# Expert-output scatters as additions onto a cleared table, in a one-core adaLN attention and top-2 expert kernel

**Profile.** How to read it: one execution, slowest core, us unless ns; L and a number is a source line. 1 busy time by engine, 2 the same in 40 slices (tenths; PEclk the granted TensorE clock), 3 DMA queues, 4 the chain that set the end, 5 groups by cost and what they waited for, 6 DMA issues and landing times.

```text
span 573.8 us, 11312 instructions
## 1 busy us (share of the span) xinstructions
PE 450.0 (78%) x3127; PEld 391.1 (68%) x3127; DVE 422.9 (74%) x1351; ACT 393.6 (69%) x956; POOL 318.8 (56%) x294
## 2 busy tenths in 40 slices
PE   4698887887878887841899999999999999995000
PEld 2467575665656656630899999999999999994000
DVE  5578675666656666445699999899999999983495
ACT  3468475564645573531699999999999999995561
POOL 0004656656565656667066666666666666886374
PEclk9799596786867796755799999999999999999555
DMA  5943111101011111111324222222222222210798
GB/s 142 303 129 104 42 35 38 44 29 44 28 45 34 38 34 38 44 47 61 77 85 125 76 80 76 77 77 78 82 80 77 75 77 71 80 48 11 275 361 242
DMA packets 56172, 50.33 MB, mean 88 GB/s; under 512 B 8442, under 2 KB 45734, under 8 KB 56113
## 3 DMA queue, kind: packets, MB, share of 16 engines
q1 hardware_dynamic: 46704, 32.22, 19.8%
q0 software_dynamic: 8640, 17.06, 8.8%
q10 hardware_dynamic: 768, 0.36, 0.2%
HBM read 27.16 MB, written 23.37 MB: 88 GB/s over the span
## 4 chain that ended last, share of the span: by engine, by line
issue 41%; PE 36%; ACT 9%; DVE 7%; DMA 2%; POOL 2%; SPq 1%; another core or an unknown queue 1%; ACTq 0%; POOLq 0%; DVEq 0%
PE bank L1176 10%; PE bank L1180 4%; ACT stage L571 4%; PE bank L1163 3%; PE bank L1165 3%; PE bank L1164 3%; PE bank L1151 2%; PE bank L1189 2%; DVE bank L960 2%; PE kv L1163 2%; PE kv L1165 2%; PE kv L1164 2%; DMA rows<-y_rows 1%; POOL routed L410 1%; ACT att L582 1%
## 5 line engine op out<-in xcount | busy, mean ns | idle before, releaser
L419 POOL DMA_INDIRECT y_rows<-hn,arena x142 | 159.4, 1123 | 101.2 <-ACT hn L589 60.6
L410 POOL DMA_INDIRECT routed<-rows,pos x128 | 138.1, 1079 | 132.1 <-DVE pos L757 97.7
L929 DVE TENSOR_TENSOR gl<-stage,gh 128x1024 fp32r<-128x1024 f32 x71 | 86.9, 1224 | 17.0 <-issue 13.6
L1176 PE MATMUL bank<-gh,W2s 128*128 128x256 f32 x568 | 81.7, 286 | 6.1 <-ACT hn L589 4.0
L1176 PEld LDWEIGHTS bank<-gh,W2s 128*128 128x128 f32 x568 | 72.5, 188 | 11.3 <-issue 11.2
L576 ACT ACTIVATE gh<-stage 128x1024 fp32r<-128x1024 f32 x71 | 75.4, 1062 | 2.3
L571 ACT ACTIVATE stage<-kv,bs 128x256 f32<-128x256 f32 x144 | 56.8, 482 | 13.2 <-PE kv L1165 13.1
L571 ACT ACTIVATE stage<-bank,bs 128x256 f32<-128x256 f32 x140 | 55.0, 476 | 14.9 <-PE bank L1165 14.9
L922 DVE CAST W2s<-W2hl 128x1024 fp32r x71 | 49.3, 695 | 6.3 <-issue 3.7
L939 DVE CAST W1s<-W1hl 128x1024 fp32r x71 | 48.7, 686 | 0.9 <-issue 0.9
L1180 PE MATMUL bank<-gl,W2s 128*128 128x256 f32 x284 | 45.7, 282 | 0.0
(11 more groups left out here) (185 smaller groups left out, 1139.1 us busy)
## 6 DMA issues: line engine op xcount, KB each, us to landing
arena<-routed SPq DMA_DIRECT2D x71, 132.0 KB
X<-in_L_attn_x SPq DMA_DIRECT2D x64, 64.0 KB, 2.1
rows<-y_rows SPq DMA_DIRECT2D x8, 512.0 KB, 7.0
stage<-y_rows SPq DMA_DIRECT2D x8, 512.0 KB, 6.5
out<-X SPq DMA_DIRECT2D x12, 256.0 KB, 6.3
y_rows<-hn,arena POOLq DMA_INDIRECT x142
W1hl<-in_L_ffn_W SPq DMA_DIRECT2D x2, 1024.0 KB, 6.8
routed<-rows,pos POOLq DMA_INDIRECT x128
```

The source lines that it names most:

```text
L410: pool.indirect_dma_start(routed, bass.IndirectOffsetOnAxis(pos[:, n % RB, k * BC + j:k * BC + j + 1], 0), rows[:, n % RB, k, j, :], None) ...
L419: pool.indirect_dma_start(y_rows, bass.IndirectOffsetOnAxis(tin[:, j.place, h, D:D + 1].bitcast(I32), 0), ysb[:, j.place % YSLOTS, h, :], ...
L929: dve.tensor_tensor(gl[:, b, :], g[:, b, :], gh[:, b, :].bitcast(F32), ALU.subtract).then_inc(S["gl_ready"], 1)
L1176: pe.matmul(y, W2s[:, b, f, i * D:(i + 1) * D], gh[:, b, f * TR:(f + 1) * TR], start=(f == 0 and i == 0), stop=False)
```

**Old kernel.**

| what | value |
|---|---|
| median of the runs | 576.71 us |
| the profiled execution's own time, and its span | 575.69 us, 573.8 us |
| busy PE, DVE, ACT, POOL | 450.0, 422.9, 393.6, 318.8 us |
| L419 scatters into y_rows, POOL | 142, mean 1123 ns, busy 159.4 us |
| L410 scatters into routed, POOL | 128, mean 1079 ns, busy 138.1 us |
| HBM read, written | 27.16 MB, 23.37 MB |

**Computes.**

```python
h = _layernorm(x) * (1 + ca) + sa
x = x + ga * attn(h)            # scan over time, M = 0.99 M + v^T k / b, output r Wo, gated
h = _layernorm(x) * (1 + cb) + sb
gate_probs = softmax(h @ Wg + bg)
topk_probs, topk_idx = top_k(gate_probs, 2)      # normalised, spread to weights
u = gelu(einsum('bsd,edf->bsef', h, W1) + b1)    # 8 experts, 128 -> 512
y = einsum('bsef,efd->bsed', u, W2) + b2         # 512 -> 128
x = x + gb * einsum('bsed,bse->bsd', y, weights)
```

**Change tried.**

`y_rows` is cleared by 32 plain DMAs on SyncE's queue, each of 256 KB from the zero columns of `padrow`, issued behind the loads of x and the first padding store. The 142 output scatters get `compute_op=ALU.add`, so each row is added to the row of zeros in HBM instead of replacing it. GpSimd waits once, ahead of the first of them, for all 32 clears.

```diff
@@ block.sync
             sp.wait_ge(S["zeroed"], 3)
             sp.dma_start(tile_rows(PAD_ROW), padding()).then_inc(S["pads_in"], 16)
+            for n in range(NH):
+                for k in range(2):
+                    sp.dma_start(y_v[n][:, k], padrow[:, 0:D].rearrange("p (a d) -> p a d", a=1).broadcast_to(
+                        (P, BC, D))).then_inc(S["y_cleared"], 16)
@@ put_y, block.gpsimd
                 for h in range(2):
                     pool.indirect_dma_start(
                         y_rows, bass.IndirectOffsetOnAxis(tin[:, j.place, h, D:D + 1].bitcast(I32), 0),
-                        ysb[:, j.place % YSLOTS, h, :], None, bounds_check=2 * NTOK - 1, oob_is_err=False).then_inc(
-                            tile_out[j.place % YSLOTS], 16)
+                        ysb[:, j.place % YSLOTS, h, :], None, bounds_check=2 * NTOK - 1, oob_is_err=False,
+                        compute_op=ALU.add).then_inc(tile_out[j.place % YSLOTS], 16)
+            pool.wait_ge(S["y_cleared"], 32 * NH)
             run_steps(pool, NTILE, SLOTS, put_y)
```

More of the change, by code:

```diff
@@ L228, in build @@
             "h2_ready", "h2_copied", "h2T_ps", "h2T_ready", "lg_ps", "t_ready", "rk_ps", "pos_ready",
-            "dve", "cum_ready", "cnt_ps", "tab_cols", "tab_ps", "pads_ready", "pads_in", "table_ready",
+            "dve", "cum_ready", "cnt_ps", "tab_cols", "tab_ps", "pads_ready", "pads_in", "y_cleared", "table_ready",
             "exp_in", "exp_ready", "w_ready",
```

**Predicted.** The prediction took TensorE to bound the expert stage, with GpSimd just inside its room. It summed 576.7 + 2 (last transfer) + 2.5 (tiles spilling over), the clears at 0, to about 581 us, range 575 to 660 us.

**Outcome.** The kernel now needs 9.0% more time.

The changed kernel took 643.22 us, the median of 12 runs (627.68 to 647.85), against 576.47 us of the kernel before (12 runs): slower, with a ratio of 1.0896 (95% interval 1.0832 to 1.096).

What follows compares the result with a forecast made beforehand.

Steps and rivals of the forecast that it cites:

- What bounds the stage: Expert stage: TensorE sets the pace at 3.45 us a tile; GpSimd has about 0.28 us of room for each scatter.
- the making of an adding scatter's descriptors: GpSimd, expert stage: estimated a quarter more time for each scatter, 0.27 us; some tiles spill over, 2 to 3 us in all.
- The clears: Attention stage: 32 added clears of 256 KB, 8.4 MB, on little-used DMA engines, cost 0 us, 3 at most.
- The transfer: Expert stage: reading the destination lengthens each transfer, hidden in buffers except the last, whose 2.09 us doubles, adding 2 us.
- The prediction's other case: Scatter transfers: DMA engines take rows one at a time, a round trip each; named beside GpSimd's doubling as leading to 690 us.
- The less likely case: Expert stage: addition doubles GpSimd's scatter to 2.14 us, 5.0 us a tile, 690 us; slower by over 2% had chance 0.45.
- the likeliest case: Whole kernel: 576.7 us plus 2 for the last transfer and 2.5 for tiles spilling over, about 581 us.

**Why the prediction held in its range and missed in its middle.**

**The main cause of the slowdown.** An adding scatter occupies GpSimd for 1.92 us on average instead of 1.12, and two of them with 0.30 us before each need 2 x (1.924 + 0.30) = 4.45 us of GpSimd, while a tile took 3.47 us before. GpSimd became the limit of the expert stage: in the profiled executions (575.69 and 643.48 us) the time from the first to the last scatter went from 244.5 to 314.6 us, which is 141 x (1.92 + 0.30) = 313 us, and TensorE idled for it. It was shown by two runs. Plain scatters with a 0.74 us memset behind each, which bring GpSimd to the same 1.95 us for a scatter and leave the transfers as they were, took 641.23 us against 589.44 us for the kernel before on that chip. And with only one of a tile's two scatters adding, a need of 3.42 us, the kernel took 571.49 us against 579.22, while the whole change took 650.89 us on that chip.

**What bounds the stage: right.** The prediction said that TensorE sets the pace and that GpSimd has a room of about 0.28 us a scatter before it becomes the limit. The mean of all 142 scatters, and the bare gap of 0.30 us instead of the 0.38 us that the prediction took, give 3.47 / 2 - 1.12 - 0.30 = 0.31 us. With one of two scatters adding, the mean scatter was 0.29 us longer and nothing was lost. What the prediction drew from it was fragile: a guessed 0.27 us against a room of 0.28 us.

**The term that failed: the making of an adding scatter's descriptors.** The estimate was a quarter more, 0.27 us. Measured with VectorE idle it is 1.54 us against 0.97, 0.57 us more, twice the estimate; in the stage as it runs it is 0.80 us more, three times. A quarter could be argued from one more read beside a read and a write, with part of the time fixed, but no row carried it, and the fixed part was a guess. The software queue went from 8640 to 24544 packets for the same 17.07 MB, that is 112 more for each of the 142 adding scatters of 128 rows, where a plain one had 32 (8640 over 270 scatters). The Trainium skill, "Collectives: The Full Stack", section "The bandwidth ceiling: the fold count and why AG ≠ RS ≠ AR", says that the reduce step of a collective sends two read descriptors per chunk where the copy step sends one. The traces agree that an addition takes more than a copy, but from 32 to 144 the packets grew 4.5 times and not twice. No run here counts the reads alone.

**The part that the prediction did not have: VectorE's work stretches GpSimd's scatters.** Of the 0.80 us more for a scatter, 0.57 us are the addition and 0.23 us are more stretch. In the profiled executions a scatter took 0.97 us at best and 1.12 on average before, and 1.54 at best and 1.92 on average with additions.

Two kinds of VectorE work stretch it. One is the multiply that makes `gl`, 1.22 us a tile. With additions, 59 scatters began in its first 1.1 us and took 2.22 us on average, the other 83 took 1.71 us. The other kind is the two copies of weights, 0.69 us each. With them cut to 64 columns the scatters that didn't begin in a multiply took 1.54 us instead of 1.71, and only 40 still began in one, at 1.92 us on average. So the cut helped in two ways: directly, and by moving the scatters against the multiply.

The expert stage went from 314.6 to 275.8 us with it, while the same cut without additions left the stage at 245.0 us. Of the 70 us that the stage gained in the profiled execution, 31 thus come with the addition alone and 39 through the copies, in both ways together. That split is rough, since the runs with copies cut were on another chip, on which the whole change was not run. The ratios of whole times are 1.057 / 0.993 = 1.064 with the copies cut and 1.090 and 1.115 with them, on the two chips where the whole change ran. By the ratios a quarter to under a half of the loss goes through the copies. The Trainium skill, "SBUF — State Buffer", section "Who interferes with whom", says that copies and casts of VectorE can take a port pair that GpSimd also uses, and that the other one then waits. By that rule, the traces agree for the copies: outside the multiply a scatter is 0.17 us shorter once they are short.

**The clears: right.** They were put at 0 us, 3 at most. With the clears and plain scatters the ratio to the kernel before was 0.998 (0.990 to 1.006), though the DMA engines were busy 68% and not 14% from 50 to 100 us.

**The transfer: right in kind, too large in size.** It was to hide in the buffers but for the last, and to add 2 us there. The last transfer took 2.68 us instead of 2.09, so 0.6 us. The prediction's other case, in which the DMA engines take the rows one at a time with a round trip each, did not come about: 0.6 us more is what all 128 rows together took.

**The less likely case was the right one, and was priced too high.** As its strongest way to another outcome the prediction named a doubling of GpSimd's time for a scatter, 5.0 us a tile and 690 us in all. What came was 1.92 us a scatter, 4.45 us a tile, and 643 us. The sum of 581 us for the likeliest case was 62 us too low, and what it lacked is GpSimd's time for an adding scatter, the one term without a row. A slowdown of over 2% had a chance of 0.45, against 0.53 for no change beyond 2%. That the range of 575 to 660 us held the result is in part luck: no case of the prediction gave a time between 581 and 690 us.

**What stays open.** No run shortened the multiply, so its part in the stretch rests on the timing in the traces: with additions and the copies cut, 34 of the 35 scatters over 1.56 us began 0.03 to 1.07 us after the start of a multiply. Why the kernel with one of two scatters adding was 1% faster than the kernel before was not tried. The additions without the clears were not tried either, as they would add onto memory that holds nothing defined.

**What to carry to other kernels.**

Price an engine off the critical path by its need per tile (busy time plus the gap before each instruction), beside the tile's time. Here GpSimd was 56% busy over the span and about 82% taken in the stage that mattered, and 0.3 us a scatter was all its room. Where a change touches the one operation that such an engine repeats and no row has its new duration, expect a threshold, as here: below it the whole change was free, above it every tile paid. So put the chances on the two sides of the threshold and not around a small sum.

A wait of TensorE for an input load can be the far end of a chain through a scatter of eight tiles before. A run that loads the suspected engine by another operation, with the transfers untouched, tells the two apart.

A mean duration can hide two populations. Setting each long instruction beside what the other engines had begun just before it, one by one, showed here what the mean and the median did not.

**What was unexpected of the hardware.**

- The same indirect scatter of 128 rows of 512 B takes GpSimd 0.97 us plain and 1.54 us with an addition, with VectorE idle, and it goes from 32 packets to 144.
- With the copies of weights cut, each scatter that began 0.06 to 1.07 us after the start of VectorE's 128x1024 multiply (1.23 us) took as long as if it had started 1.10 us into it: the 32 adding ones took 2.63 to 2.65 us less their lag, and the 12 plain ones 2.07 or 2.08 us less it. One that began ahead of the multiply was not lengthened by it: with additions, the 102 others took 1.54 us on average.
- VectorE's copies of 128x1024 stretch scatters too: outside the multiply adding ones took 1.71 us on average, and 1.54 us with the copies cut. The other way round it was seen too: beside the memsets VectorE's W2s copy took 837 ns on average between 320 and 500 us, against 695 ns before.
- 8.4 MB of plain stores, 512 B a piece, from 50 to 75 us, beside GpSimd's scatters into another table, cost no measurable time.
